# Fewer waits and copies in VectorE's attention loops, and two preparation blocks moved beside other work

## The chip, the cores and the metric

The kernel runs on one core of a Trainium2 chip. The metric is device microseconds of one execution. An execution of the kernel before took 5658.51 us as the median of three (5653.59 to 5661.25). Below, PE is TensorE, DVE is VectorE, ACT is ScalarE, POOL is GpSimd and SP is SyncE.

## What is computed

A graph network and dense layers over 6250 nodes of 256 values and 106250 edges (100000 random ones and a loop at each node), sorted by their target. The part that the change touches:

```python
def gat_layer(x, W, a_l, a_r, b, src, dst, num_nodes):
    heads, d = a_l.shape
    z = (x @ W).reshape(num_nodes, heads, d)
    el = jnp.einsum('nhd,hd->nh', z, a_l)
    er = jnp.einsum('nhd,hd->nh', z, a_r)
    e = el[src] + er[dst]
    e = jnp.where(e > 0, e, NEG_SLOPE * e)
    m = jax.ops.segment_max(e, dst, num_segments=num_nodes)
    ex = jnp.exp(e - m[dst])
    s = jax.ops.segment_sum(ex, dst, num_segments=num_nodes)
    alpha = ex / s[dst]
    out = jax.ops.segment_sum(z[src] * alpha[:, :, None], dst, num_segments=num_nodes)
    return out + b[None, :, :]
...
h = gat_layer(node_feats, W1, al1, ar1, b1, src, dst, N)      # two heads of 128
h = jax.nn.relu(h.reshape(N, HEADS * HID))
out = gat_layer(h, W2, al2, ar2, b2, src, dst, N)             # one head of 256
...
x = x + _L0_gnn_ref(_layernorm(x, axis=-1), src, dst, ...)    # the first residual
x_mid = (x @ W_x + b_x).reshape(B, N, H, D).transpose(0, 2, 1, 3)
temp = jnp.clip(temperature, 0.1, 5.0)
slice_weights = jax.nn.softmax((x_mid @ W_slice + b_slice) / temp, axis=-1)
```

Behind it come the slice attention, two rounds of sums over the edges with normalization and dense layers, and a last dense layer.

## The kernel before

The nodes are 49 tiles (`NB`) of 128 rows. The edges are cut into 128-row steps by target tile, eight to a group (`GS`), 110 groups (`NG`). Every stage is a block of its own, in which each engine has a list of instructions in written order, tied by semaphores; at a block's end all engines meet in a barrier. The stages in order, with the line of each function's work:

- `plan_steps` and `gat1_tables`: plan, normalized rows times the first weight, table rows to HBM.
- `spread_attention` for two heads (L834 on): the smallest logit, and each step's target logits spread over the partitions by PE (L880), copied out of PSUM by DVE (L854) and split in bfloat16 parts (L860 to L866).
- `edge_pass` "e1" for two heads: the first pass.
- `gat2_tables`: first `add_attention_columns` (L814 on), a block of its own: SP loads the second weight and its two attention vectors (L796, L798), DVE multiplies and adds them up into two more columns of the weight (L808, L810). Then `weight_sums` (L1299 loads the bias; L1307 and L1309 invert the sums), then the dense loop (L1270 on).
- `spread_attention` and `edge_pass` "e2" for one head: the second pass.
- `first_residual`: `weight_sums`, and `row_moments`, a loop over 49 tiles in unrolled sevens: SP loads a tile of x (L1331), POOL adds the bias (L1327), DVE scales the sums and adds (L1323) and takes statistics (L710), ACT stores (L1334). `finish_moments` follows (L718 to L739).
- `slice_logits`, a block of its own: SP loads five weights (L1358), PE multiplies the head weights by the slice weight (L1365, L1369), DVE widens the bias, clips and inverts the temperature (L1375 to L1378) and scales the products (L1383 to L1388). Then `slice_weights` (L750 is its first DVE instruction).

In an edge pass one step of the loop is a slot `s`; all engines run `unrolled` loops of four slots (`RING`) a turn, with a backward branch on each engine (L63). In slot `s` DVE works on three groups at once: for group `s-1` it takes the maxima of the turned logits from PSUM (L1041), copies known values (L1046) and the kept maximum (L1048), lifts (L1051), and goes on in small instructions to the clipped exponent (L1128); for group `s+1` it builds the selection matrices (L987) and lifts the gathered terms (L997); for group `s-2` it adds PE's eight products into the target rows (L1027, `add(0)` to `add(7)`), with the small instructions between. PE transposes the masked logits (L1153), multiplies (L1168) and picks target values (L1191); ACT masks (L1217), scales by the weights (L1240) and takes exponents (L1234, L1251); POOL gathers eight times 128 rows a slot (L965) into a ring of four groups; SP loads the steps' targets. The wait for a semaphore stands in the instruction itself where there is room for it, and else in an instruction ahead of it.

## Time and profile before

| | |
|---|---|
| median of the runs | 5658.51 us (5653.59 to 5661.25) |
| profiled execution | 5661.47 us, span 5659.5 us |
| busy: PE, DVE, ACT, POOL | 3804.1, 3856.7, 2117.0, 3494.1 us |
| first pass | about 186 to 1490 us |
| block of the attention columns | 1490 to 1499.6 us |
| second pass | about 1600 to 2724 us |
| first residual with statistics | 2724 to 2795 us |
| block of the slice logits | 2795 to 2815 us |

No engine is busy over the whole span (DVE 68%, PE 67%), since the stages have different bounds. The shares of the span therefore say little; each stage is read by itself, from what ends the idle time of its engines.

### The profile page before, as it was taken

What the parts mean: (1) busy time and instruction counts of PE and PEld (TensorE: products, weight loads), DVE (VectorE), ACT (ScalarE), POOL (GpSimd) and SP (SyncE); (2) the same over time, 40 slices, a digit from 0 to 9 for tenths busy, and PEclk for the clock granted to TensorE, in tenths of its full rate; (3) what the DMA queues carried; (4) which work ended last, traced back from release to release, by engine and by line L of the source; (5) the groups of instructions that cost most, each with busy time, mean ns of one, the idle gap of its engine ahead of it and who ended that gap; (6) DMA issues with size and microseconds to landing.
All of it is one profiled execution on the core that took longest, in us unless ns stands there. A gap on an engine that the chain in (4) does not pass through costs nothing. (4 is left out here: it accounts for less than half of the span.)

```text
span 5659.5 us, 87365 instructions
## 1 busy us (share of the span) xinstructions
PE 3804.1 (67%) x19039; PEld 2687.7 (47%) x19039; DVE 3856.7 (68%) x11085; ACT 2117.0 (37%) x6995; POOL 3494.1 (62%) x3697
## 2 busy tenths in 40 slices
PE   5566666777656777677398666666667566666657
PEld 3455555555434444444245444444445344444445
DVE  6688888888868888888686655555553455555556
ACT  0588888888546555555131000000003000000004
POOL 1566666666157777777331477777771777777762
PEclk7789888888979998999698878878887777777779
DMA  3344444444244444444302533333332333333332
GB/s 99 106 116 118 115 114 115 112 115 115 72 116 131 131 132 132 130 131 131 103 0 58 151 105 105 105 105 105 105 105 70 108 105 104 105 105 105 105 89 94
DMA packets 285943, 603.81 MB, mean 107 GB/s; under 512 B 70680, under 2 KB 143702, under 8 KB 285735
## 3 DMA queue, kind: packets, MB, share of 16 engines
q0 software_dynamic: 169600, 466.20, 30.3%
q1 hardware_dynamic: 95658, 116.40, 6.9%
q10 hardware_dynamic: 20476, 19.28, 1.0%
q14 instruction: 181, 1.47, 0.1%
q8 instruction: 28, 0.46, 0.0%
HBM read 555.40 MB, written 46.21 MB: 106 GB/s over the span
## 5 line engine op out<-in xcount | busy, mean ns | idle before, releaser
L965 POOL DMA_INDIRECT work<-rows_gat,idx_ring x1760 | 1674.1, 951 | 937.0 <-issue 480.1
L1853 POOL DMA_INDIRECT work<-rows_gin,gin_idx x1764 | 1672.6, 948 | 797.1 <-issue 673.1
L1971 PE MATMUL psum<-work,hot 128*128 128x257 f32 (+1 forms) x3528 | 1261.3, 520 | 800.5 <-DMA work<-rows_gin,gin_idx 401.4
L1912 DVE SCALAR_TENSOR_TENSOR arena<-arena,step_same,psum 128x257 f32 (+1 forms) x1764 | 848.8, 481 | 951.5 <-PE psum L1971 735.5
L1971 PEld LDWEIGHTS psum<-work,hot 128*128 128x128 f32 x3528 | 879.5, 264 | 1150.4 <-issue 570.1
L1168 PE MATMUL psum<-arena,hot 128*128 128x258 f32 (+1 forms) x3520 | 1089.9, 438 | 261.1 <-DVE arena L1027 197.8
L1027 DVE SCALAR_TENSOR_TENSOR arena<-arena,psum 128x129 f32 (+1 forms) x2640 | 956.5, 389 | 167.4 <-PE psum L1168 83.5
L1217 ACT ACTIVATE arena<-hot,arena 128x128 f32<-128x128 f32 x2640 | 794.0, 387 | 535.7 <-DVE arena L997 495.2
L1168 PEld LDWEIGHTS psum<-arena,hot 128*128 128x128 f32 x3520 | 655.2, 209 | 559.2 <-DVE arena L1027 322.4
L1240 ACT ACTIVATE arena<-work,arena 128x129 f32<-128x129 f32 (+1 forms) x2640 | 891.7, 425 | 13.0 <-ACT arena L1234 4.7
L1153 PE MATMUL psum<-ident,arena 128*128 128x128 f32 x2640 | 489.2, 342 | 466.1 <-DVE arena L1041 327.1
L1153 PEld LDWEIGHTS psum<-ident,arena 128*128 128x128 f32 x2640 | 388.2, 177 | 592.6 <-issue 309.9
L2052 ACT ACTIVATE arena<-psum,er_steps 128x128 f32 (+1 forms) x196 | 61.7, 365 | 1107.4 <-PE psum L2009 555.0
L1041 DVE TENSOR_REDUCE arena<-psum 128x8 f32<-128x1024 f32 (+1 forms) x440 | 399.3, 949 | 70.7 <-issue 70.0
L1864 DVE TENSOR_TENSOR hot<-psum,step_dst 128x1152 f32<-128x1152 f32 x196 | 264.2, 1349 | 12.2 <-issue 12.0
L987 DVE TENSOR_TENSOR hot<-psum,step_dst 128x1024 f32<-128x1024 f32 x220 | 269.3, 1224 | 0.1
L1191 PEld LDWEIGHTS psum<-arena 128*128 128x128 bf16 x5280 | 158.8, 97 | 118.4 <-DVE arena L1086 99.8
L2037 ACT ACTIVATE er_steps<-psum 128x256 f32<-128x256 f32 x98 | 36.4, 371 | 463.1 <-PE psum L1994 463.1
L1191 PE MATMUL psum<-arena 128*128 128x4 bf16 (+1 forms) x5280 | 166.7, 164 | 51.5 <-DVE arena L1086 51.3
L997 DVE TENSOR_SCALAR arena<-work,low 128x16 f32<-128x16 f32 (+1 forms) x220 | 67.0, 305 | 178.6 <-DMA work<-rows_gat,idx_ring 176.1
L2036 ACT ACTIVATE er_parts<-psum 1x128 f32<-1x128 f32 x49 | 13.1, 267 | 396.2 <-PE psum L1996 396.2
L618 PE MATMUL psum<-hot,work 128*128 128x260 f32 (+2 forms) x588 | 156.4, 391 | 0.0
(299 smaller groups left out, 3534.1 us busy)
## 6 DMA issues: line engine op xcount, KB each, us to landing
arena<-dl_rows SPq DMA_DIRECT2D x220, 256.0 KB
work<-rows_gin,gin_idx POOLq DMA_INDIRECT x1764, 2.8
work<-rows_gat,idx_ring POOLq DMA_INDIRECT x1760
rows_gat<-work SPq DMA_DIRECT2D x49, 130.0 KB, 1.9
rows_gat<-work SPq DMA_DIRECT2D x49, 129.0 KB, 2.1
rows_gin<-arena ACTq DMA_DIRECT2D x49, 128.5 KB, 3.5
x_rows<-arena ACTq DMA_DIRECT2D x49, 128.0 KB, 2.4
work<-x_rows SPq DMA_DIRECT2D x49, 128.0 KB, 3.5
```

What stands on the lines that cost most here:

```text
L965: nc.gpsimd.indirect_dma_start(ring[:, c, j], None, table, bass.IndirectOffsetOnAxis(ap=idx_ring[:, c, j:j + 1], axis=0)).then_inc(rows_in ...
L987: nc.vector.tensor_tensor(pick[:, q], iota_ps.unsqueeze(1).to_broadcast([P, GS, P]), core.step_dst[:, cols(g, GS)].unsqueeze(2).to_broadca ...
L1027: nc.vector.scalar_tensor_tensor(own, own, keep, sums(j)[:, h * unit:(h + 1) * unit], ALU.mult, ALU.add).then_inc(added[j], 1)
L1041: nc.vector.tensor_reduce(top.rearrange("p j h -> p (j h)")[:, a * (G4 // 2):(a + 1) * (G4 // 2)], turned[:, (c - 1) % TURNED].rearrange(" ...
L1153: last = nc.tensor.transpose(turned[:, c % TURNED, n * P:(n + 1) * P], masked[:, j, h], core.ident[:])
L1168: nc.tensor.matmul(sums(j), pick[:, (c - 2) % RING, j], rhs, start=True, stop=True)\
L1191: last = nc.tensor.matmul(at_edge[:, j], pick_t[:, (c + 1) % 2, j], known[:, (c + 1) % 2, i, j], start=(i == 0), stop=(i == 2))
L1217: last = nc.scalar.activation(masked[:, j, h], pick[:, q, j], ACT.Copy, scale=lift[:, q, j, h:h + 1])
L1240: last = nc.scalar.activation(weighted[:, r, j, h * unit:(h + 1) * unit], ring[:, (c - 2) % RING, j, h * unit:(h + 1) * unit], ACT.Copy, s ...
L1853: nc.gpsimd.indirect_dma_start(ring[:, c, j], None, table, bass.IndirectOffsetOnAxis(ap=idx_ring[:, c, j:j + 1], axis=0)).then_inc(rows_in ...
L1912: nc.vector.scalar_tensor_tensor(own, own, same[:, j:j + 1], sums(j), ALU.mult, ALU.add)\
L1971: nc.tensor.matmul(sums(j), pick[:, c % 2, j], ring[:, c, j], start=True, stop=True)\
```

## The change

Three things, in the order in which they run.

The second weight's attention columns move from their own block into the first `spread_attention`. SP loads there into a new tile, `w2_wide`; DVE does the products behind its two copies of the turned values and ahead of the spread ones. The vectors' place in `work` moves, so that it is free there. `gat2_tables` starts with `weight_sums`.

In `edge_pass` DVE loses the waits that others imply (for `sums_done`, `masked_set`, `edge_done` twice, `scale_set`, `weight_set`), and `kept_max` becomes one row of 17 values a head in place of two of nine, so that the copy of the last kept maximum to the other half (L1048) is left out in every second slot. The body of one turn is 283 instructions on DVE in place of 302 in the first pass, and 212 in place of 231 in the second, waits counted.

`slice_logits` becomes the class `SliceLogits`, whose parts run inside the first residual's `row_moments`: ACT issues the five loads ahead of its stores, PE multiplies, DVE widens the bias behind the seventh tile and scales the products behind the last one.

```diff
-def add_attention_columns(nc, core, w, vecs, heads, wk):
-
-    with ExitStack() as st:
-        w_in, = sems(nc, st, "w_in")
-        block = st.enter_context(nc.Block())
-
-        @block.sync
-        def _(sp):
-            load_attention(core, sp, w, vecs, wk, w_in)
...
-def spread_attention(nc, core, heads):
+def spread_attention(nc, core, heads, w2=None, vecs2=None):
...
+        if w2 is not None:
+            @block.sync
+            def _(sp):
+                load_attention(core, sp, w2, vecs2, core.w2_wide, w_in)
...
             last.then_inc(er_copied, 1)
+            if w2 is not None:
+                attention_columns(nc, core, dve, 1, core.w2_wide, w_in)
...
-                ge(dve, sums_done[GS - 1], g - RING + 1)
...
-                ge(dve, masked_set, 2 * (g - RING + 1))
...
-                    ge(dve, edge_done, s - 2)
                     nc.vector.tensor_copy(known[:, r, :, :, 0:heads].rearrange("p i j h -> p i h j"),
                                           core.er_parts[:, :, 0:heads, cols(gm, GS)])
-                    nc.vector.tensor_copy(kept_max[:, r, :, 0:1], kept_max[:, 1 - r, :, GS:GS + 1])
+                    if r == 0:
+                        nc.vector.tensor_copy(kept_max[:, :, 0:1], kept_max[:, :, 2 * GS:2 * GS + 1])
 
...
-                    ge(dve, edge_done, s - 1)
...
-                    nc.vector.tensor_tensor(kept_max[:, r, :, 1:GS + 1], part[0], part[1], ALU.add)\
-                        .then_inc(kept_set, 1)
+                    kept = kept_max[:, :, r * GS + 1:(r + 1) * GS + 1]
+                    nc.vector.tensor_tensor(kept, part[0], part[1], ALU.add).then_inc(kept_set, 1)
...
-                    ge(dve, scale_set, s - 1)
                     nc.vector.tensor_tensor(drop.rearrange("p j h -> p h j"), drop_a.rearrange("p j h -> p h j"),
-                                            kept_max[:, r, :, 1:GS + 1], ALU.subtract).then_inc(fall_set, 1)
+                                            kept, ALU.subtract).then_inc(fall_set, 1)
 
                     dve.wait_ge(edge_done, s)
...
-                    ge(dve, weight_set, s - 1)
...
-def gat2_tables(nc, core, w2, al2, ar2, b1, table):
-
-    wk = core.hot[:, 0:2, 0:D + 2]
+def gat2_tables(nc, core, b1, table):
+
+    wk = core.w2_wide
...
-    add_attention_columns(nc, core, w2, (al2, ar2), 1, wk)
     weight_sums(nc, core, "s1", H1, inv, b1, bias, rows)
...
+                if beside is not None and isinstance(s, int) and s == DEEP - 1:
+                    beside.widen_bias(dve)
             unrolled(dve, NB + last, DEEP, slot, DEEP, 7)
+            if beside is not None:
+                beside.scale_maps(dve)
...
+            if beside is not None:
+                beside.load_weights(act)
...
+    def load_weights(self, act):
+        for t, a in self.sources:
+            act.dma_start(t, a).then_inc(self.weights_in, 16)
+
+    def map_weights(self, pe):
+        nc, bank = self.nc, self.core.bank
+        pe.wait_ge(self.weights_in, 80)
+        for k in range(2):
...
+                nc.tensor.matmul(bank(k)[:, h * NSL:(h + 1) * NSL], self.wx[:, h, k * P:(k + 1) * P], self.ws,
+                                 start=True, stop=True)
+        pe.wait_ge(self.bias_wide_set, 1)
+        for h in range(NH):
+            last = nc.tensor.matmul(bank(2)[:, h * NSL:(h + 1) * NSL], self.bx_wide[:, h], self.ws, start=True, stop=True)
+        last.then_inc(self.maps_done, 1)
+
+    def widen_bias(self, dve):
+        nc = self.nc
+        dve.wait_ge(self.weights_in, 80)
+        nc.vector.tensor_copy(self.bx_wide, self.bx.unsqueeze(2).to_broadcast([DH, NH, P])).then_inc(self.bias_wide_set, 1)
+        nc.vector.tensor_scalar(self.inv_t, self.inv_t, 0.1, 5.0, ALU.max, ALU.min)
+        dve.drain()
+        nc.vector.reciprocal(self.inv_t, self.inv_t)
+
+    def scale_maps(self, dve):
+        nc, bank = self.nc, self.core.bank
+        dve.drain()
+        dve.wait_ge(self.maps_done, 1)
+        wide = self.inv_t.unsqueeze(2).to_broadcast([P, NH, NSL])
+        for k in range(2):
+            nc.vector.tensor_tensor(self.wl[:, k].rearrange("p (h g) -> p h g", h=NH),
+                                    bank(k).rearrange("p (h g) -> p h g", h=NH), wide, ALU.mult)
+        nc.vector.tensor_tensor(self.biased, bank(2).rearrange("p (h g) -> p h g", h=NH),
+                                self.bs.unsqueeze(1).to_broadcast([P, NH, NSL]), ALU.add)
+        dve.drain()
+        nc.vector.tensor_tensor(self.bl.rearrange("p (h g) -> p h g", h=NH), self.biased, wide, ALU.mult)
```

DVE in the first pass, the second reduce of a turn up to the scan, before. The names e1_... are the pass's semaphores:

```order
L1041 TENSOR_REDUCE arena<-psum 128x8 [waits e1_turned_done]
L84 REGISTER_ALU
L1046 ISA [waits e1_edge_done]
L1046 COPY arena<-er_parts 128x3x2x8
L1048 COPY arena<-arena 128x2
L1050 REGISTER_ALU
L1051 ISA [waits e1_top_read]
L1051 SCALAR_TENSOR_TENSOR arena<-arena,low,er_steps 128x16
L987 ISA [waits e1_sums_done7]
L987 TENSOR_TENSOR hot<-psum,step_dst 128x1024
```

And the same stretch now:

```order
L1045 TENSOR_REDUCE arena<-psum 128x8 [waits e1_turned_done]
L1049 ISA
L1049 COPY arena<-er_parts 128x3x2x8
L1054 REGISTER_ALU
L1055 ISA [waits e1_top_read]
L1055 SCALAR_TENSOR_TENSOR arena<-arena,low,er_steps 128x16
L993 ISA
L993 TENSOR_TENSOR hot<-psum,step_dst 128x1024
```

The copy, a register instruction and two waits are gone; the instructions that carried the waits stay, as they set registers.

DVE in the first spreading, from the turned values to the split, before:

```order
L849 COPY work<-psum 49x128
L854 COPY er_steps<-psum 128x896 [waits er_spread] x2
L860 CAST er_parts<-er_steps 128x1792
L862 TENSOR_TENSOR work<-er_steps,er_parts 128x1792
L864 CAST er_parts<-work 128x1792
```

And now, with the loads' semaphore `w2_in`:

```order
L854 COPY work<-psum 49x128
L823 TENSOR_TENSOR work<-w_wide,work 128x256 [waits w2_in]
L825 TENSOR_REDUCE w_wide<-work 128x1
L823 TENSOR_TENSOR work<-w_wide,work 128x256
L825 TENSOR_REDUCE w_wide<-work 128x1
L823 TENSOR_TENSOR work<-w_wide,work 128x256
L825 TENSOR_REDUCE w_wide<-work 128x1
L823 TENSOR_TENSOR work<-w_wide,work 128x256
L825 TENSOR_REDUCE w_wide<-work 128x1
L861 COPY er_steps<-psum 128x896 [waits er_spread] x2
L867 CAST er_parts<-er_steps 128x1792
```

Eight instructions and a wait for the loads stand ahead of the copies of PE's spread values.

## Rows read from the trace of the kernel before

**Rows 1.** Groups by line, DVE, first pass: count | busy, mean ns | idle
```profile
L1027 DVE SCALAR_TENSOR_TENSOR arena<-arena,psum 128x129 f32 x1474 | 447.5, 343 | 73.9 <-PE psum L1168 66.3 <-issue 4.2
L1041 DVE TENSOR_REDUCE arena<-psum 128x8 f32<-128x1024 f32 x184 | 216.0, 1215 | 64.1 <-issue 64.1
L987 DVE TENSOR_TENSOR hot<-psum,step_dst 128x1024 f32<-128x1024 f32 x92 | 112.7, 1225 | 0.0
```

**Rows 2.** DVE timeline, start of a turn: start us, us, operation
```profile
475.73 2.35 DVE L1041 TENSOR_REDUCE arena<-psum 128x8 f32<-128x1024 f32 x2 [2.61 <-issue]
...
478.11 0.16 DVE L1048 COPY arena<-arena 128x2 f32<-128x2 f32 x1
478.23 0.23 DVE L1051 SCALAR_TENSOR_TENSOR arena<-arena,low,er_steps 128x16 f32<-128x16 f32 x1
```

**Rows 3.** DMA queue of instructions: 335.6:1410.6, 479:482, 497:500, 518:520.2; packets, MB
```profile
q14 instruction: 116, 0.95, 0.3%
...
q14 instruction: 1, 0.01, 0.6%
...
q14 instruction: 1, 0.01, 0.7%
...
q14 instruction: 1, 0.01, 0.9%
```

**Rows 4.** Two turns of the loop: busy per engine, granted clock, DMA
```profile
520.30:564.90 44.60, 28.84 (x224) 21.32 (x224) 40.25 (x146) 39.64 (x141) 30.03 (x32) 0.96 0.43 118
564.90:612.40 47.50, 34.51 (x224) 26.98 (x224) 40.37 (x145) 39.79 (x141) 30.74 (x33) 0.82 0.41 114
```

**Rows 5.** ScalarE in a step of the short turn, in order of time
```profile
544.21 0.22 ACT L1234 ACTIVATE arena<-arena 128x16 f32<-128x16 f32 x1 [0.52 <-DVE arena L1128]
```

**Rows 6.** Gathers of the second pass: durations, first and last start
```profile
L965 POOL DMA_INDIRECT work<-rows_gat,idx_ring x712: 942/947/1213, 1799.1 to 2694.1; - x178
```

**Rows 7.** The same on POOL's timeline
```profile
2001.98 0.95 POOL L965 DMA_INDIRECT work<-rows_gat,idx_ring  x1 [0.30 <-issue]
2003.23 0.95 POOL L965 DMA_INDIRECT work<-rows_gat,idx_ring  x1 [0.30 <-issue]
```

**Rows 8.** All engines between the first pass and the second tables
```profile
1490.12 0.39 SPq L796 DMA_DIRECT2D hot<-L_gnn_W  x1
...
1495.48 0.42 DVE L808 TENSOR_TENSOR work<-hot,work 128x256 f32<-128x256 f32 x1 [5.64 <-DMA work<-L_gnn_ar]
...
1499.62 0.33 SPq L1299 DMA_DIRECT2D hot<-L_gnn_b  x1
```

**Rows 9.** All engines in the first spreading
```profile
169.02 0.25 DVE L841 TENSOR_REDUCE work<-el 128x1 f32<-128x98 f32 x1 [2.24 <-PEq L573]
...
174.74 1.09 DVE L854 COPY er_steps<-psum 128x896 f32<-128x896 f32 x1 [3.44 <-PE psum L880]
...
177.73 1.09 DVE L854 COPY er_steps<-psum 128x896 f32<-128x896 f32 x1 [1.89 <-PE psum L880]
```

**Rows 10.** All engines from the residual's last tile to the slice weights
```profile
2789.41 0.94 DVE L710 BATCH_NORM_STATS2 moments<-arena 128x6 f32<-128x256 f32 x2
...
2792.68 0.25 DVE L718 TENSOR_TENSOR moments<-moments 128x49 f32<-128x49 f32 x1 [2.33 <-PEq L648]
...
2795.18 0.75 SPq L1358 DMA_DIRECT2D work<-w_xt  x1
...
2801.42 0.69 DVE L1375 COPY work<-work 64x1024 f32<-64x1024 f32 x1 [6.49 <-DMA work<-temperature]
...
2811.97 1.29 DVE L1383 TENSOR_TENSOR hot<-psum,work 128x512 f32<-128x512 f32 x2 [9.52 <-PE psum L1369]
...
2814.93 1.95 DVE L750 TENSOR_SCALAR work<-arena,moments 128x256 f32<-128x256 f32 x3 [0.31 <-PEq L1349]
```

**Rows 11.** The residual's POOL additions, one line's view
```profile
L1327 POOL TENSOR_TENSOR work<-work,hot x49: 718/723/952, 2729.4 to 2787.4; 128x256 f32<-128x256 f32 x49
...
  DMA work<-x: 56.2, 35
```

More of the change, by code:

```diff
@@ L640, in _, with row_moments @@
                 sp.wait_ge(stored[r], 16 * ((NB + 3 - r) // 4))
-def row_moments(nc, core, name, steps, rows, load=None, store=None, side=None):
+def row_moments(nc, core, name, steps, rows, load=None, store=None, side=None, beside=None):
     last = len(steps)
@@ L668, in slot, with _ @@
                     dve.drain()
+                if beside is not None and isinstance(s, int) and s == DEEP - 1:
+                    beside.widen_bias(dve)
             unrolled(dve, NB + last, DEEP, slot, DEEP, 7)
+            if beside is not None:
+                beside.scale_maps(dve)
+        if beside is not None:
+            @block.tensor
+            def _(pe):
+                beside.map_weights(pe)
         if side is not None:
@@ L698, in slot @@
                 store(act, s).then_inc(kept[c], 16)
+            if beside is not None:
+                beside.load_weights(act)
             if store is None:
@@ L801, in attention_columns @@
 def attention_columns(nc, core, dve, heads, wk, w_in):
-    prod = core.work[:, 2 * D:4 * D]
+    prod = core.work[:, ATTENTION_AT + 2 * D:ATTENTION_AT + 3 * D]
     dve.wait_ge(w_in, 48)
@@ L908, in edge_pass @@
         run_max = take(2 * heads * (GS + 1)).rearrange("p (r h j) -> p r h j", r=2, h=heads)
-        kept_max = take(2 * heads * (GS + 1)).rearrange("p (r h j) -> p r h j", r=2, h=heads)
+        kept_max = take(heads * (2 * GS + 1)).rearrange("p (h j) -> p h j", h=heads)
         known = take(6 * G4).bitcast(BF16).rearrange("p (r i j n) -> p r i j n", r=2, i=3, j=GS)
@@ L1309, in _, with first_residual @@
             nc.vector.reciprocal(inv, inv)
-def first_residual(nc, core, x, b2, x1_rows):
+def first_residual(nc, core, x, b2, x1_rows, beside):
     inv = core.hot[:, 3, 0:NB].rearrange("p (b h) -> p b h", b=NB)
@@ new lines, in first_residual, with __init__ @@
+    row_moments(nc, core, "x1", (own_part,), place, load, store, add_bias, beside)
+class SliceLogits:
+    def __init__(self, nc, core, stack, w_xt, b_x, w_slice, b_slice, temp, wl, bl):
+        at = DEEP * D
+        self.nc, self.core, self.wl, self.bl = nc, core, wl, bl
+        self.wx = core.work[0:DH, at:at + NH * D].rearrange("c (h k) -> c h k", h=NH)
+        at += NH * D
+        self.ws, self.bx = core.work[0:DH, at:at + NSL], core.work[0:DH, at + NSL:at + NSL + NH]
+        at += NSL + NH
+        self.bx_wide = core.work[0:DH, at:at + NH * P].rearrange("c (h p) -> c h p", h=NH)
+        at += NH * P
+        self.bs, self.inv_t = core.work[:, at:at + NSL], core.work[:, at + NSL:at + NSL + NH]
+        at += NSL + NH
+        self.biased = core.work[:, at:at + NH * NSL].rearrange("p (h g) -> p h g", h=NH)
+        self.sources = ((self.wx, w_xt.rearrange("(h c) k -> c h k", h=NH)), (self.ws, w_slice), (self.bx, b_x),
+                        (self.bs, b_slice.partition_broadcast(P)), (self.inv_t, temp.partition_broadcast(P)))
+        self.weights_in, self.bias_wide_set, self.maps_done = sems(nc, stack, "weights_in bias_wide_set maps_done")
+    def load_weights(self, act):
[5 more added lines that the diff above has]
+        for k in range(2):
+            for h in range(NH):
+                nc.tensor.matmul(bank(k)[:, h * NSL:(h + 1) * NSL], self.wx[:, h, k * P:(k + 1) * P], self.ws,
[23 more added lines that the diff above has]
+        nc.vector.tensor_tensor(self.bl.rearrange("p (h g) -> p h g", h=NH), self.biased, wide, ALU.mult)
@@ L2231, in gnn_program @@
         gat1_tables(nc, core, rows1)
[L2232 removed]
+        spread_attention(nc, core, H1, a["L0_gnn_W2"], (a["L0_gnn_al2"], a["L0_gnn_ar2"]))
         edge_pass(nc, core, "e1", rows1, ROW1, H1, True)
[L2234 removed]
+        gat2_tables(nc, core, a["L0_gnn_b1"], rows2)
         spread_attention(nc, core, 1)
         edge_pass(nc, core, "e2", rows2, ROW2, 1, True)
[L2237 removed]
         wl = core.hot[:, 0].rearrange("p (k n) -> p k n", k=2)
         bl = core.hot[:, 1, 0:NH * NSL]
[L2241 removed]
+        with ExitStack() as logits:
+            beside = SliceLogits(nc, core, logits, a["w_xt"], a["b_xt"], a["L0_ffn_W_slice"], a["L0_ffn_b_slice"],
+                                 a["temperature"], wl, bl)
+            first_residual(nc, core, a["x"], a["L0_gnn_b2"], x1_rows, beside)
         total = slice_weights(nc, core, wl, bl)
```

63 lines of the change are left out of this document (6 added, 57 removed).

## The prediction, made before the changed kernel ran

> **What bounds the kernel now.** I read the busy time by stage first, then, in each stage that the diff touches, what ended VectorE's (DVE's) idle time, and then the stretches of timeline around the moved blocks. The kernel is a row of stages with a barrier between blocks, so each stage has its own bound.
>
> The *first attention pass* (two heads) is a loop of four steps a turn. In 1075 us of it stand 184 halves of the L1041 reduce, so 92 steps, 23 turns, 46.7 us a turn [rows 1]. DVE idles there for two things: 64.1 us in front of L1041, ended by nothing that the profile shows ("issue"), and 66.3 us in front of the L1027 additions, for TensorE (PE) [rows 1]. The first is one stall a turn: in the turn shown L1041 starts at 475.73 after 2.61 us with nothing to wait for [rows 2]. The instruction queue says why: 116 fetches in the same stretch, five a turn [rows 3]. In the turn that starts at 472.8 one comes right behind the backward branch, one behind the restart, and one each at 480.6, 498.4 and 519.2 [rows 3]. Laid against the program (one body is 302 instructions, waits and drains counted) the last three fall where DVE's sequencer passes positions 17, 145 and 273: a boundary every 128 instructions. So the body lies in four blocks of code, a fifth is fetched ahead when the fourth is entered, and the first is gone when the branch wants it. The second pass's body (231 instructions) touches three such blocks and has no instruction fetch at all in its loop.
> The second wait depends on PE's clock. The turn from 520.3 took 44.6 us at a granted clock of 0.96, the next 47.5 us at 0.82 [rows 4]; 23 turns in 1075 us are then a mix of about 6 short and 17 long. In the long ones the transposes and products run partly at 1.2 GHz, and DVE waits for PE in front of the first addition of each step; in the short ones DVE itself is late.
>
> The *second pass* (one head) is bound by GpSimd (POOL). Its gathers start 1.25 us apart with 0.95 us of work and 0.30 us of issue, and no semaphore between them; 712 of them, 89 steps, take 895 us [rows 6, 7]. Eight a step are 10.0 us at that spacing, and a step takes 10.06. DVE waits for the rows there.
>
> *Between the passes* is a block by itself for the second weight's attention columns: weights asked for at 1490.12, first product at 1495.48, next block's first DMA at 1499.62 [rows 8]. *Behind the first residual* is another for the slice logits, from 2795.18 to 2814.93 [rows 10].
>
> **The change, part by part.**
> 1. *Attention columns out of their block: -9.5 us.* The bias DMA L1299 would go out at 1490.1 instead of 1499.6 [rows 8]; what follows it keeps its length.
> 2. *The same work in the first spreading: +1.7 us.* SP issues three DMAs as that block starts (169.0, L841 stands at 169.02 [rows 9]); DVE starts the columns 5.4 us later, as in [rows 8], so at 174.4, and needs 3.9 us (4.14 from the first product to L1299, less 0.25 of barrier), until 178.3. The two L854 copies behind them now start at 174.74 and 177.73, each when PE has its product [rows 9]; they would start at about 178.4 and 179.4. The second one, on which all that follows hangs, is 1.7 us late. PE's products cover the rest. Bounds: 0 if the weights land 2 us sooner, +3.9 if the columns hide behind nothing.
> 3. *Slice logits out of their block: -19.7 us* (2814.93 less 2795.25, where the next block could start) [rows 10].
> 4. *The same work beside the residual.* PE's 48 products (10 us) have no other PE work there, and more than 50 us of room. DVE's L1374 to L1377 come after the seventh tile: 1.1 us of DVE. The residual's pace is that of the x loads (49 POOL additions start in 58 us, 1.18 a tile, and they waited for DMA 35 times [rows 11]), so I take +0.6, between 0 and 1.1. The weights need 6.2 us from first issue to use [rows 10], about 2733.4, and are wanted at about 2736: no wait, +2 at worst. They are 0.57 MB, as much as 4.5 tiles of x; if they displace x tile for tile that is +5.3 us, if the engines have room 0. POOL idles between the loads and the loads are spread, so I take +2.0. ScalarE issues them ahead of its stores: some 3 us (0.75 for the first [rows 10]), while its first store has to wait for DVE anyway. Last, DVE scales the maps behind its last statistics, which end at 2790.35: 2.7 us as now (2811.97 to 2814.93, less 0.25 of barrier), to 2793.1, while the block now ends with its stores just before L718 at 2792.68, a barrier's 0.3 earlier: +0.8 [rows 10]. Together +3.4, bounds 0 and +9.
> 5. *Bodies shortened, first pass.* 19 instructions fewer in 302: two copies, fifteen waits and three register instructions, and one register instruction more. A copy, L1048, costs 0.11 us from start to start [rows 2]; 55 in the pass would be 6 us if DVE were late everywhere. It stands ahead of the step's first addition, so in long turns it only lengthens the wait for PE; of the two that go in a short turn one stands in the step that waits there too. That leaves one copy in some 7 turns, -0.8. The waits removed had been reached before; DVE's sequencer runs ahead during instructions of 0.16 to 1.2 us, and the engine shows no idle time at L987, in front of which one of them stands [rows 1], so 0. *The stall stays.* In the changed program the loop starts 8 instructions further on and is 283 long: boundaries at 9, 137 and 265. 265 is still inside, the body still lies in four blocks, the fifth is still fetched, now about 17 instructions ahead of the branch instead of 29. ScalarE could not gain much either: it waits only 0.52 us for DVE in a step of a short turn [rows 5].
> The Trainium skill (Runtime: NRT & Kernel Launch, "Instruction fetch mechanics") has an engine hold two blocks of 256 instructions and fetch again when a taken branch leaves them. By that rule alone a body of 283 stalls only if it starts in the last 26 places of a block, and one of 302 in the last 45; the trace agrees that a branch out of what is held stalls, and shows the fetches every 128 instructions [rows 3]. The sum with the rule in place of the positions would be the rival A below.
> 6. *Second pass: 0.* 19 fewer as well, but POOL sets the pace; at best the 0.06 us over the floor in each of 110 steps, -6.
>
> Sum: -9.5 + 1.7 - 19.7 + 3.4 - 0.8 = **-24.9 us**. The profiled execution took 5661.5 (span 5659.5), 3.0 above the median of the runs; 5661.5 - 24.9 = 5636.6, or **5633.5** beside the median 5658.5.
>
> **What could move it inside the forecast.** The mix of short and long turns depends on how a turn falls against the clock's changes, and a turn shortened by 0.1 us may fall otherwise. All short would be -19 turns of 2.9 (26 turns in the pass), -55; all long +20. I take no shift, and let the range reach some way to both.
>
> **Rivals.**
> *A, the stall goes*: the first block is overwritten only when the fifth has landed, and that fetch is now asked for nearer to the branch, or the loop stands otherwise than I count. Then 26 x 2.6 = -68, and with PE no longer idle for 5 us at each turn most turns are short: 4 x 10.2 = 41 a turn, -150 at most, while POOL's 10.0 a step is a floor of 40. About -68 to -130 on top: near 5535. Against it: the fifth block is asked for in both programs, and in this trace every turn of this loop stalls. 10%. The Trainium skill's blocks of 256 (same page and section) would make it likelier, as 283 seldom leaves two of them.
> *B, the moved stages are not hidden*: if the columns cost 3.9, the seventh tile 1.1, the x loads lose 5.3 and the tail 2.7, the sum is -17.0; with 6 to 20 us of longer turns in the first pass it is -11 to +3, about 5655. 7%.
> *C, slower*: in the first pass the missed block now queues behind the fifth one's fetch, which is still under way, and position 9 comes before the second block is there. Restart comes 1.8 us after a fetch has begun. If each of 26 turns paid all of that, +47: 5681. It decides from 36 / 26 = 1.4 us a turn on. Against it: the fifth is asked for more than 1 us ahead of the branch, and DVE works 2.3 us on L1041 before it needs position 9. 3%.
> *Forecast*: 80%.
>
> **How the numbers follow.** Range 5600 to 5650: below, more short turns (12 of the 19) with the second pass at its floor in part; above, the costs of parts 2 and 4 at their upper ends with a few more long turns. Outside are A and most of B and C. Of differences within 0.2% (11 us) a measurement of this kernel can't tell. Faster by over 0.2%: 80 + 10, less 1 for a forecast that ends high, 0.89; within 0.2%: 0.08; slower: 0.03.
>
> **What would show each step.** No L798 between the passes, L1299's DMA right behind the last addition; L861 copies late by 1.7 us; no block behind the residual, its last POOL addition 1 to 4 us later after the start; in the first pass L1045 idle for about 2.6 us once a turn and five fetches a turn; turns of 44.5 and 47.5 us; the second pass at 10.0 to 10.1 a step. I am wrong in the main if the first pass is shorter by more than 55 us (A), or its stall is longer than 4 us (C).

## The result, and the profile after

The changed kernel takes **5586.15 us** (5581.84 to 5593.0), a ratio of **0.9876** [0.9861, 0.9891] to the kernel before on the same chip (5657.32). That is 71 us less; 25 were forecast and the range ended at 5600. The profiled span went from 5659.5 to 5582.9.

Cut at the same events of both traces, the 76.6 us of the span come from:

| stretch | before, us | after, us | difference | forecast |
|---|---|---|---|---|
| start to the first reduce of the first pass | 208.7 | 209.1 | +0.4 (the spreading itself +1.4) | +1.7 |
| first attention pass, to the addition ahead of its last reduce | 1264.1 | 1216.5 | **-47.6** | -0.8 |
| on to the last addition of the second pass | 1250.9 | 1236.1 | -14.8 (-9.5 the block, about -5 the pass) | -9.5 |
| residual: first POOL addition to the map of moments (L718, now L730) | 63.3 | 71.3 | **+8.0** | +3.4 |
| on to the first slice weights (L750, now L762) | 22.3 | 2.6 | -19.7 | -19.7 |
| the rest | 2844.6 | 2841.7 | -2.9 | 0 |

(The 5.6 us between the second pass and the residual are the same in both.)

The additions and the reduce of the first pass, as VectorE's groups by line in 330:1385 (count, then busy time and mean, then idle time and what ended it); they answer to [rows 1]:
```profile
L1031 DVE SCALAR_TENSOR_TENSOR arena<-arena,psum 128x129 f32 x1515 | 456.0, 343 | 30.7 <-PE psum L1166 28.8 <-issue 0.5
L1045 DVE TENSOR_REDUCE arena<-psum 128x8 f32<-128x1024 f32 x190 | 223.2, 1216 | 64.9 <-issue 64.9
```
The stall is there as before: 64.9 us in front of the reduce, ended by nothing that the profile shows. The wait for PE fell from 66.3 us to 28.8.

VectorE's timeline at the start of a turn (start, length, operation), for [rows 2]:
```profile
469.46 2.36 DVE L1045 TENSOR_REDUCE arena<-psum 128x8 f32<-128x1024 f32 x2 [2.64 <-issue]
472.32 0.24 DVE L1055 SCALAR_TENSOR_TENSOR arena<-arena,low,er_steps 128x16 f32<-128x16 f32 x1 [0.33 <-issue]
```
The same stall of 2.6 us. The copy that stood between them is gone, and in its place are 0.33 us of nothing; position 9 of the body, where the second block of code begins, now lies there.

The instruction queue in 330:1385 (packets, MB, share), for [rows 3]:
```profile
q14 instruction: 120, 0.98, 0.3%
```
Still five fetches a turn.

The same stretch as a window (length; busy time and instructions of PE, PE's loads, DVE, ACT and POOL; granted clock, DMA share, GB/s):
```profile
330.00:1385.00 1055.00, 691.95 (x5288) 513.70 (x5287) 948.50 (x3359) 938.15 (x3315) 716.00 (x758) 0.95 0.43 120
```
The granted clock is 0.95, near the 0.96 of the short turn of [rows 4]. Taken turn by turn (25 from branch to branch), before had 9 turns under 45.5 us and the changed kernel has 24. That is the 48 us: 15 turns, some 3.3 us each. These are counts of one profiled execution of each kernel, as are all counts of turns below.

The first spreading, for [rows 9]:
```profile
167.97 0.25 DVE L846 TENSOR_REDUCE work<-el 128x1 f32<-128x98 f32 x1 [2.34 <-PEq L574]
...
173.28 0.42 DVE L823 TENSOR_TENSOR work<-w_wide,work 128x256 f32<-128x256 f32 x1 [3.33 <-DMA work<-L_gnn_ar]
...
176.76 0.42 DVE L825 TENSOR_REDUCE w_wide<-work 128x1 f32<-128x256 f32 x1
177.09 2.08 DVE L861 COPY er_steps<-psum 128x896 f32<-128x896 f32 x2
```
The columns take 3.9 us, and both copies stand behind them in one piece, with no wait for PE between them.

Between the passes, for [rows 8]:
```profile
1440.00 2.27 DVE L1031 SCALAR_TENSOR_TENSOR arena<-arena,psum 128x129 f32 x8 [0.25 <-PE psum L1166]
...
1442.54 0.34 SPq L1296 DMA_DIRECT2D hot<-L_gnn_b  x1
```
The bias goes out behind the last addition.

The residual, for [rows 10] and [rows 11]:
```profile
2665.28 0.73 ACTq L1357 DMA_DIRECT2D work<-w_xt  x1
...
2667.36 0.72 POOL L1324 TENSOR_TENSOR work<-work,hot 128x256 f32<-128x256 f32 x1 [34.85 <-DMA work<-x]
...
2671.89 2.27 POOL L1324 TENSOR_TENSOR work<-work,hot 128x256 f32<-128x256 f32 x3 [3.80 <-DMA work<-x]
...
2734.57 0.94 DVE L722 BATCH_NORM_STATS2 moments<-arena 128x6 f32<-128x256 f32 x2
2735.65 1.29 DVE L1385 TENSOR_TENSOR hot<-psum,work 128x512 f32<-128x512 f32 x2
...
2738.66 0.25 DVE L730 TENSOR_TENSOR moments<-moments 128x49 f32<-128x49 f32 x1 [0.36 <-PEq L649]
2741.22 1.02 DVE L762 TENSOR_SCALAR work<-arena,moments 128x256 f32<-128x256 f32 x2 [0.32 <-PEq L743]
```
The second tile's addition waits 3.80 us for its x, while the slice weights are under way; before, it came 0.68 us after the first. L1385 follows the statistics without a wait, so PE's products were ready, and the next block comes 2.56 us behind L730.

### The profile page after: what moved, and what is told of

It reads as the page before. It is cut to its first block and busy times, and to the rows that moved or that the text cites. A ratio compares the mean times of both kernels' runs of the same rounds, so it can differ in the third digit from the quotient of the medians.

```text
span 5582.9 us, 86319 instructions
## 1 busy us (share of the span) xinstructions
PE 3724.8 (67%) x19039; PEld 2615.6 (47%) x19039; DVE 3839.9 (69%) x10975; ACT 2112.7 (38%) x6995; POOL 3487.0 (62%) x3697
## 5 line engine op out<-in xcount | busy, mean ns | idle before, releaser
L1166 PE MATMUL psum<-arena,hot 128*128 128x258 f32 (+1 forms) x3520 | 1058.6, 427 | 246.7 <-DVE arena L1031 187.9
L1166 PEld LDWEIGHTS psum<-arena,hot 128*128 128x128 f32 x3520 | 633.0, 203 | 538.3 <-DVE arena L1031 315.0
L1151 PE MATMUL psum<-ident,arena 128*128 128x128 f32 x2640 | 441.5, 315 | 472.9 <-DVE arena L1045 323.6
L1151 PEld LDWEIGHTS psum<-ident,arena 128*128 128x128 f32 x2640 | 341.1, 161 | 604.4 <-issue 318.7
L1478 POOL TENSOR_TENSOR work<-work 128x512 f32<-128x512 f32 (+1 forms) x49 | 64.2, 1310 | 144.0 <-DVE work L1448 144.0
```

Source lines behind the costliest of these rows:

```text
L1151: last = nc.tensor.transpose(turned[:, c % TURNED, n * P:(n + 1) * P], masked[:, j, h], core.ident[:])
L1166: nc.tensor.matmul(sums(j), pick[:, (c - 2) % RING, j], rhs, start=True, stop=True)\
```

## The experiments

**What the numbers are.** The theory from the forecast was that the stall hangs on blocks of 128 instructions, and that the rest is edits and moved stages. So three things are told of each kernel beside its time: how many instructions VectorE's loop body has and at which place of a block it starts (before: 302, 111; the change: 283, 119; places are counted from the program; the distances between kernels are exact, while all of them together may be one or two off), how many of 25 turns are short, and the mean stall. The stall in this table is the idle time in front of a turn's first reduce, as the timeline shows it, as a mean of the 25 turns; the expectations quote a count of the same stall that is 0.04 to 0.1 us higher (2.75 where the table has 2.70, 3.84 for 3.74). "First pass" goes from the first reduce to the addition ahead of the last one, 17 to 18 us before the pass ends. "Into the fourth" is how many instructions the branch stands behind the start of the fourth block.

| kernel | body / place | into the fourth | stall, us | short of 25 | first pass, us | ratio |
|---|---|---|---|---|---|---|
| passes_only | 283 / 103 | 2 | 3.74 | 0 | 1295.9 | 1.0037 [1.0022, 1.0052] |
| waits_only | 285 / 104 | 5 | 3.42 | 0 | 1294.2 | 1.0035 [1.0023, 1.0046] |
| passes_shift8 | 283 / 111 | 10 | 3.02 | 0 | 1294.5 | 1.0043 [1.0030, 1.0057] |
| copies_only | 300 / 110 | 26 | 2.82 | 11 | 1256.3 | 0.9984 [0.9974, 0.9994] |
| before | 302 / 111 | 29 | 2.80 | 9 | 1264.1 | 1 |
| copies_shift9 | 300 / 119 | 35 | 2.84 | 14 | 1248.4 | 0.9951 [0.9927, 0.9975] |
| before_shift8 | 302 / 119 | 37 | 2.81 | 14 | 1245.9 | 0.9947 [0.9927, 0.9967] |
| waits_shift15 | 285 / 119 | 20 | 2.74 | 14 | 1246.1 | 0.9964 [0.9951, 0.9977] |
| copy_back | 285 / 120 | 21 | 2.75 | 17 | 1239.5 | 0.9904 [0.9882, 0.9926] |
| **after** | 283 / 119 | 18 | 2.70 | 24 | 1216.5 | 0.9876 [0.9861, 0.9891] |
| after_late | 283 / 119 | 18 | 2.67 | 23 | 1219.9 | 0.9877 [0.9861, 0.9894] |
| passes_shift16 | 283 / 119 | 18 | 2.66 | 25 | 1211.9 | 0.9908 [0.9892, 0.9925] |
| before_shift16 | 302 / 127 | none | 0.06 | 25 | 1153.7 | 0.9809 [0.9792, 0.9826] |
| before_shift24 | 302 / 135 | none | 0.06 | 25 | 1152.7 | 0.9810 [0.9793, 0.9826] |
| moves_only | 302 / 127 | none | 0.07 | 25 | 1151.8 | 0.9771 [0.9757, 0.9786] |
| after_shift16 | 283 / 135 | none | 0.06 | 24 | 1157.9 | 0.9747 [0.9729, 0.9766] |
| late_shift16 | 283 / 135 | none | 0.06 | 25 | 1158.4 | 0.9765 [0.9746, 0.9783] |

The turns of one kernel depend on the execution as well: the four of before_shift8 lie between 5614.87 and 5636.36 us, and its profiled one is the longest; so is that of copies_shift9 (5652.74 beside a median of 5640.11). Differences of a few short turns between two kernels are therefore not told apart, while 0 and 23 to 25 are.

**One part of the change alone.** copies_only keeps the one copy in two; waits_only drops the six waits that other waits imply; passes_only does both. None has the moved stages.
```diff
-                    nc.vector.tensor_copy(kept_max[:, r, :, 0:1], kept_max[:, 1 - r, :, GS:GS + 1])
+                    if r == 0:
+                        nc.vector.tensor_copy(kept_max[:, :, 0:1], kept_max[:, :, 2 * GS:2 * GS + 1])
```


> The kernel before with only the kept maxima in one row, so that the copy is left out in every second slot; every wait stays. Theory (the 0.1 us that a copy takes out of a turn decides whether a turn stays short, 44.5 us at a granted clock near 0.95, or falls back to long ones of 47.5): nearly all turns of the first pass short, the pass 40 to 50 us shorter, ratio to before 0.991 to 0.993. Rival (the waits did it, by the time DVE's sequencer spends on them): ratio 0.999 to 1.000, 6 to 9 short turns in 25 as before.


```diff
-                ge(dve, sums_done[GS - 1], g - RING + 1)
-                ge(dve, masked_set, 2 * (g - RING + 1))
...
-                    ge(dve, edge_done, s - 2)
...
-                    ge(dve, scale_set, s - 1)
```


> The kernel before with only the six waits removed; both copies stay. Theory of the copies: as before, 6 to 9 short turns, ratio 0.998 to 1.000. Rival (the waits): nearly all turns short, ratio 0.991 to 0.993. Where both give part, the turns are shortened by both and any 0.1 us is enough.

> The kernel before with the edits inside the edge pass alone, no block moved. Both theories: nearly all turns short, the pass some 48 us shorter, ratio near 0.991; with the moved blocks worth 25 to 29 us this gives the changed kernel's 0.9876. By my count the turn's body lies in four blocks of code, the fourth holding only its last two instructions: if blocks are counted as I did the stall of 2.6 us stays (turns 44.4); if the first block is given up only when the fifth has landed, the stall goes here and turns are near 41.7 (ratio near 0.98).


All three expectations of the time missed. The copies give 0.9984, 8 us in the first pass, with two more short turns. The waits and the two together make the kernel **slower** than before, 1.0035 and 1.0037: no turn is short. VectorE's groups of passes_only in 330:1410:
```profile
L1025 DVE SCALAR_TENSOR_TENSOR arena<-arena,psum 128x129 f32 x1445 | 437.3, 344 | 80.8 <-PE psum L1163 75.5 <-issue 3.7
L1039 DVE TENSOR_REDUCE arena<-psum 128x8 f32<-128x1024 f32 x180 | 211.5, 1216 | 86.1 <-issue 86.1
```
The window holds 23 stalls, so one is 3.7 us, 0.9 more than before. The fewer waits also shorten what stands ahead of the loop: it starts at place 103 instead of 111, and its branch comes 2 instructions after the fourth block was entered. In the turn whose branch is at 476.90 the instruction queue starts a fetch at 477.56, behind the branch, and the next one at 478.83; in the turn of [rows 2], whose branch is at 472.77, the first of these came at 470.98, 1.8 us ahead of it, and the next at 473.76, 1.0 us behind it.

**The same edits where the change has them.** Idle drains of VectorE ahead of the loop move it; they run once and change no result.
```diff
             nc.vector.tensor_copy(iota_ps, core.iota_col[:])
             dve.drain()
+            if heads == 2:
+                for _n in range(16):
+                    dve.drain()
             select(0, 0, 0)
```


> The kernel before with the edits inside the edge pass alone, and 16 idle instructions ahead of the loop, so that its 283 instructions start at the same place of a block (119) as in the changed kernel. Theory (the place of the code sets how long the stall at the backward branch is, and with the stall the turns fall short or long): stall 2.75 us instead of 3.84, nearly all turns short, ratio to before 0.991 to 0.993. Rival (the moved blocks did it, by where in the clock's changes the pass begins): long turns as in the passes alone, ratio 1.003.

> The kernel before with 8 idle instructions ahead of the loop, so that only the place of its 302 instructions changes, to that of the changed kernel (119). The branch then stands 37 instructions behind the fourth block's start in place of 29. Theory of work per turn (waits and copies matter): 9 to 11 short turns, ratio 0.999 to 1.001. Rival (the place alone): nearly all short, ratio 0.991.


passes_shift16 is passes_only with 16 drains, before_shift8 is the kernel before with 8; both stand at place 119, as the change does. The same source edits that cost 0.4% at place 103 now stand at 0.9908, every turn short. But 8 drains in the kernel before, with nothing edited, are worth 0.5% too; their 14 short turns lie between the theory's 9 to 11 and the rival's nearly all.

**Each half of the edits at that place**, with 15 and 9 drains:

> The kernel before with the six waits removed (body 285) and 15 idle instructions, so that it starts at place 119 as the changed kernel. Theory (fewer waits, fewer copies and the place each make more turns short): more short turns than the 14 in 25 with the place alone and fewer than the 25 with both, as 17 with the copy put back: ratio 0.991 to 0.994. Rival (waits cost nothing, as I had them): 14, ratio 0.995.

> The kernel before with only the kept maxima in one row (body 300) and 9 idle instructions, place 119. Theory: 16 to 22 short turns in 25, ratio 0.991 to 0.994. Rival (the copy costs nothing since the step waits for PE anyway): 14, ratio 0.995.


Neither half gives more than the place alone, as the rivals had it: 14 short turns in all three, at ratios of 0.9951, 0.9964 and 0.9947 that aren't told apart. Only both together give 25.

**The copy put back** in the changed kernel, into a target that nothing reads:
```diff
                     if r == 0:
                         nc.vector.tensor_copy(kept_max[:, :, 0:1], kept_max[:, :, 2 * GS:2 * GS + 1])
+                    else:
+                        nc.vector.tensor_copy(spare, kept_max[:, :, 2 * GS:2 * GS + 1])
```


> The changed kernel with a copy of the same size put back where the change left one out (its target is unused), so that DVE has the old work per turn and only the waits are fewer; body 285, one place further. Theory of the copy (0.1 us a step decides): 5 to 12 short turns, 5605 to 5625 us, ratio 0.991 to 0.994. Rival (the waits and the place decide): as the changed kernel, ratio 0.9876.


Two short copies a turn, and the short turns fall from 24 to 17, the time rises by some 15 us; that lies between the theory's 5 to 12 turns and the rival's 24. The two kernels also differ by a place and by two instructions of the body. By step, the copy itself costs less than 0.1 us: the third step of a short turn takes 10.09 us in the change, 10.17 in before.

**The edits at before's own place**, passes_only with 8 drains:

> The shortened bodies alone, with 8 idle drains of VectorE ahead of the first pass's loop, so that it stands at place 111, exactly where the loop of before stands (body 283; the branch comes 10 instructions after the start of the fourth block). If the edits themselves shorten a turn by the copy's 0.1 us and nothing else, and place counts only through the stall: stall between 2.75 (seen at 17) and 3.46 (seen at 5), about 3.1 us, which cancels most of it; turns mixed, 5 to 15 of 25 short, first pass 1245 to 1275 us, ratio 0.995 to 1.002. Rival, the edits alone make all turns short wherever the loop stands: 25 short, 1212 us, ratio 0.991. Rival, slower as at place 103: no short turn, 1295 us, 1.003.


1.0043, no short turn, with a stall only 0.2 us longer than before's: the theory's 5 to 15 short turns missed, and the last rival came. Its window, and that of passes_shift16, both in 330:1280:
```profile
330.00:1280.00 950.00, 686.09 (x4462) 534.63 (x4460) 797.09 (x2827) 792.61 (x2786) 601.99 (x637) 0.82 0.40 112
```
```profile
330.00:1280.00 950.00, 619.58 (x4779) 459.90 (x4780) 856.80 (x3028) 846.34 (x2990) 646.73 (x684) 0.96 0.43 120
```
The two differ by eight idle instructions that run once. The first is at a granted clock of 0.82 over the whole stretch, with a stall of 3.02 us; the second at 0.96, with 2.66. The same window of passes_only:
```profile
330.00:1280.00 950.00, 642.04 (x4434) 494.05 (x4432) 796.40 (x2822) 791.56 (x2782) 606.54 (x637) 0.87 0.41 112
```
It has no short turn either and the longest stall, but a granted clock of 0.87, as before has with 9 short turns. The clock of the stretch alone doesn't give the length of the turns.

**The block rule itself.** If the fourth block is what evicts the first, a loop that starts at the beginning of a block and needs three of them has no stall.

> The changed kernel with 16 idle instructions (drains) ahead of the first pass's loop on DVE, so that by my count its 283 instructions start at place 7 of a block of 128 and lie in three blocks in place of four. Theory of the blocks: no stall at L1045, no instruction fetches for DVE inside the loop, a turn some 2.6 to 3 us shorter, near 41.6, 26 of them: 5510 to 5520 us, ratio to before near 0.975. Rival (the length alone decides, or blocks of 256): the stall stays, ratio 0.9876 as the changed kernel.

> The kernel before with 24 idle instructions ahead of the loop: by my count its 302 instructions then lie in three blocks of code. Theory of the blocks: no stall, no instruction fetches in the loop, a turn 2.6 us or more shorter, first pass near 1150 us, ratio to before 0.975 to 0.985; with the moved blocks' 18 us and the shorter work per turn it comes near the changed kernel without stall (0.975). Rival (a body over 256 or over 300 instructions stalls wherever it stands): ratio 0.995 to 1.0 as with 8 idle instructions.

> The kernel before with 16 idle drains ahead of the first pass's loop: body 302, place 127, branch 45 instructions after the fourth block's start. The partner of moves_only. Going by place 119 (0.9947, 14 short turns), the stall stays at 2.85 us and there are 9 to 16 short turns: 1240 to 1264 us, ratio 0.994 to 1.0. If a place further on makes ever more turns short: over 18, 1235 us, 0.992.


Confirmed, in both bodies: the stall and the fetches are gone in all kernels at places 127 and 135. The DMA queues of after_shift16 in 330:1280 hold no instructions at all:
```profile
q0 software_dynamic: 34334, 95.28, 37.1%
q1 hardware_dynamic: 12816, 23.34, 8.3%
```
and VectorE's groups of before_shift16 in the same stretch:
```profile
L1027 DVE SCALAR_TENSOR_TENSOR arena<-arena,psum 128x129 f32 x1440 | 433.4, 344 | 35.4 <-PE psum L1171 34.8
L1041 DVE TENSOR_REDUCE arena<-psum 128x8 f32<-128x1024 f32 x182 | 214.0, 1218 | 1.3
```
The 64 us of stall in 1075 us are 1.3 us in 950. A turn is 42.1 us in the mean, 2.4 less than a short one and 5.6 less than a long one, and it is a mix as well. Two turns of before_shift16, one of each kind:
```profile
500.00:541.00 41.00, 27.72 (x224) 19.97 (x224) 39.98 (x145) 39.77 (x141) 29.94 (x32) 1.00 0.46 127
582.00:626.00 44.00, 31.57 (x224) 24.33 (x224) 40.00 (x145) 39.52 (x139) 30.70 (x33) 0.88 0.44 122
```
Of its 25 turns 17 take 41 us, at the full clock, and 8 some 44.5. The expectation for before_shift16 was that the stall stays, as place 127 still leaves one instruction in the old block by the count. It went. Either all places are one higher than counted, as they may be, and the body starts right at a block, or the rule is not quite this one; at place 135 the two agree.
The Trainium skill (Runtime: NRT & Kernel Launch, "Instruction fetch mechanics") speaks of two pages of 256 instructions and of a fetch when a branch leaves them. What the trace shows is fetches of 8 KB (116 for 0.95 MB), the last three of a turn at positions 17, 145 and 273 of the body, 128 instructions apart [rows 3]. Which kernels stall does not decide between the two. The places here are counted within a block of 128: if the loop of before starts at 111 of a page of 256, its 302 instructions lie in two pages, and by the page's rule nothing would stall where 2.80 us were measured; if it starts at 239, it reaches a third page, and then that rule and four held blocks of 128 give a stall for the same twelve kernels. No run tells which of the two it is.

**The moved stages alone**, with the pass as it was before:

> The two moved stages (columns and logits) with the attention pass as it was before (body 302, place 127: the branch comes 45 instructions after the start of the fourth block). The attention block is gone (-9.5 + 1.4), the slice logits' block is gone (-19.7), the residual is 8 us longer: -19.8 beyond whatever the pass does. If the pass's turns depend on body and place alone, the first pass is that of before_shift16 within 3 us and this kernel is 18 to 20 us under it. If the moved stages also account for the short turns (through the clock that they leave), the first pass has over 20 short turns here, 1220 us, and not in before_shift16: ratio 0.988.


Against before_shift16 at the same place: 5531.6 and 5553.1, -21.5 us, and the same first pass within 2 us. Neither of the two has the stall, so they don't tell whether the moved stages have a part in the short and long turns of a kernel that has it; passes_shift16 without the stages and the change with them do, with 25 and 24 short turns at the same place. The moved stages have no part in the turns. At place 119, after against passes_shift16 is -18 by the ratios (0.0032 of 5657). Forecast for them together: -24.1.

**The weights asked for later.** ScalarE asks for the slice weights behind its seventh store instead of ahead of the first, and VectorE widens the bias at a later tile. after_late is that alone; late_shift16 has the 16 drains too.
```diff
-                if beside is not None and isinstance(s, int) and s == DEEP - 1:
+                if beside is not None and isinstance(s, int) and s == NB - 6:
                     beside.widen_bias(dve)
...
-            if beside is not None:
-                beside.load_weights(act)
+                if beside is not None and isinstance(s, int) and s == DEEP - 1:
+                    beside.load_weights(act)
```


> The changed kernel with the slice logits' weights asked for behind ACT's seventh store and the bias widened near the end; the first pass is untouched. Theory: the residual stage takes 65 us in place of 71.3 as its second tile no longer waits, all else the same: 5580 us, ratio 0.9865. Rival: the same 5586.

> The changed kernel with the 16 idle instructions, and the slice logits' weights asked for by ACT behind its seventh store in place of ahead of the first, with the bias widened near the end. Theory (of the 8.0 us by which the residual stage grew about 4.5 came from weights that held up the second to seventh tile of x): the second POOL addition no longer waits 3.8 us, 2 to 5 us less than the changed kernel with 16 idle instructions (5522.3): 5517 to 5520, ratio 0.974. Rival (bytes cost the same wherever they move): the same time within 1 us.


POOL's additions of after_late by line, and the same line of after: count, durations, first and last start, then what ended the idle time:
```profile
L1324 POOL TENSOR_TENSOR work<-work,hot x49: 716/724/1017, 2672.7 to 2732.3; 128x256 f32<-128x256 f32 x49
...
  DMA work<-x: 56.3, 30
```
```profile
L1324 POOL TENSOR_TENSOR work<-work,hot x49: 716/722/1169, 2667.4 to 2732.7; 128x256 f32<-128x256 f32 x49
...
  DMA work<-x: 63.2, 37
```
The stretch from the first to the last addition goes from 65.3 to 59.6 us, and the wait for x back to the 56 of [rows 11]. The stage is 66.4 instead of 71.3 us; with the 16 drains it is 65.0 in late_shift16 and 67.8 in after_shift16. One trace each measures this stage roughly: it takes 62.8 to 66.0 us in the eleven kernels that have the weights in a block of their own, and 67.8 to 71.3 in the four that ask for them ahead of the first store. The wait of the second tile is clear of that: its addition starts 3.7 to 4.5 us behind the first in these four, and 0.7 in all others. The whole kernel is the same within its interval, 0.9877 against 0.9876: 5 us are less than a measurement of it tells apart, and the profile's rest of the program was 2.6 us longer that time. With the drains the medians differ by 2.5 us the way the theory had it, and the ratios by 0.0018 the other way, within their intervals; that pair doesn't decide either.

**The fastest**: after_shift16 at 5522.29 us and late_shift16 at 5519.84, under before (by 2.4 to 2.5%) and under the change (by 1.1 to 1.3%). The two aren't told apart, nor is moves_only (5531.6) by its ratio.

## Why the prediction missed, point by point

**The step that failed** is in *What could move it inside the forecast*: "I take no shift". The mix of short and long turns was priced at -55 if all became short and +20 if all became long, and then left at zero, with a range that held 12 of the 19. The change came out with 24 of 25 short, -48 us, and the time lies below the range. The term's ground, that a turn "may fall otherwise", gave no reason for zero; it was also read from a mix of about 6 short in 23, where the trace has 9 in 25. The runs show that both ends of that term are real: the same edits gave 0 short turns at places 103 and 111, and 25 at place 119. Once both edits are in, every kernel that still had the stall sat at one end of the term or the other, and none between.

What the edits of the pass are worth, by place, from the first pass alone:

| place | without the edits | with them | edits |
|---|---|---|---|
| 111 | before 1264.1 | passes_shift8 1294.5 | +30 |
| 119 | before_shift8 1245.9 | passes_shift16 1211.9 | -34 |
| 135, no stall | before_shift24 1152.7 | after_shift16 1157.9 | +5 |

So of the 48 us, 18 are the 8 places by which the change pushes the loop on (16 further for the moved columns, less 8 for the waits that go ahead of the loop), and the rest is the edits at that place. These are single profiles: by the ratios the place alone is worth 30 us (before_shift8) and the edits at place 119 another 22, so the split is rough, and the sign of each is not. The direct gain is less than 0.1 us in a step. Without the stall the first pass is 4 to 7 us longer with the edits (two kernels against three), while the whole kernel is not told apart from moves_only.

*Why turns go one way or the other* is not shown. By kernel there is an order: bodies with both edits had 23 to 25 short turns at a mean stall of 2.66 to 2.70, and none at 3.02 and 3.74; the others had 9 to 17 at 2.74 to 2.84, and waits_only none at 3.42. Turn by turn the order breaks down. In the change four short turns stand behind stalls of 2.87 to 2.92 us, while all eight turns of passes_shift8 behind stalls of 2.85 to 2.90 are long; in before a stall of 3.09 stands ahead of a short turn and one of 2.61 ahead of a long one. Nor does the granted clock of the stretch follow the stall (0.83 at 3.42, 0.87 at 3.74, 0.82 at 3.02). And in before_shift8 the stall is 2.95 us ahead of long turns and 2.69 ahead of short ones, so that a mean can be longer because the turns are long. No run changed the stall with code and place kept; the cause of the mix stays open, as does why waits and copies each alone at place 119 did nothing.

**Part 1**, the block between the passes, -9.5: right. **Part 2**, +1.7: right in its mechanism and nearly its size, +1.4; the columns started at 173.28, 5.3 us behind the first reduce as taken from [rows 8].

**Part 3**, -19.7: right. **Part 4**, +3.4 with a bound of 9: the term for the x loads was mis-sized. It was +2.0, on the ground that POOL idles between the loads; the second tile alone waited 3.80 us, and the stage was 8.0 us longer with 0.8 of it the tail, as forecast (4.5 to 8.0 us longer over the four kernels that ask for the weights there). Taken "tile for tile" (5.3), as its own upper bound did, the sum is 0.6 + 5.3 + 0.8 = 6.7, near the 8.0. after_late shows that it is when the loads are asked for: later, the stage is 3.1 us over before, tail and seventh tile among it.

**Part 5**: the copy -0.8 and the waits 0 fell with the mix. *The stall stays*: right, with five fetches a turn, boundaries at 9, 137 and 265, and the branch 18 instructions into the fourth block. **Part 6**, 0 with -6 at best: about -5 in the profile of the change, but before and its three copies with idle instructions, whose second pass is the same code, already spread over 4.8 us there; so nothing is shown beyond zero.

**Rival A** did not come, since the loop stayed in four blocks; before_shift16 and before_shift24 show that its price was near: -110 us in the first pass against the -68 to -130 it was given. **Rival B** came by half: the moved stages were worth -19.8 us by the traces, between the -24.1 of parts 1 to 4 and the -16.2 of the rival, as the residual's +8.0 is near its 9.1 and the columns' +1.4 is not near its 3.9. It did not decide the result. **Rival C** did not come in the change, but passes_only is it: the branch comes as the fifth block is being asked for, the stall is 0.9 us longer, and the kernel slower than before; that the missed block queues behind that fetch fits the order of the fetches and no more. Its threshold was set at 1.4 us a turn; with the turns going long as well, 0.2 us (passes_shift8) was enough.

## What to carry to other kernels

Count VectorE's loop body and its start in blocks of 128 instructions, and look for instruction fetches inside the loop: idle instructions ahead of it that let it fit three blocks gave 1.9% here, more than the whole change. Without that, an edit to the body, or to anything ahead of it on that engine, is an edit to the stall, and must be tried at two or three places before it is called good or bad: the same edits of the pass cost 30 us at one place, gained 22 to 34 at the next, and cost 5 where there was no stall. Where a term can end at either of two values far apart and nothing says which, a forecast between them needs a range that holds both.

## What the runs showed of the hardware

- VectorE's loop of 283 to 302 instructions stalled 2.7 to 3.7 us at each backward branch in the twelve kernels in which it touches four blocks of 128 by the count, with five fetches of 8 KB a turn; in the five in which it fits three (the two at place 127 only if all places are one higher), 0.06 us and no fetch. The stall was longest when the branch came right behind the start of the fourth block (3.74 us at 2 instructions, 3.42 at 5, 3.02 at 10, 2.7 to 2.8 from 18 on).
- In front of L1055, where position 9 and so a block boundary lies, the change shows 0.33 us of idle time that before does not have there; that a late block causes it is read from the place alone.
- 0.57 MB of weights asked for just ahead of a stream of 128 KB tiles delayed the second tile by 3.8 us in the change, and by 3.0 to 3.9 in the four kernels that do so. Asked for seven tiles later, they left the second addition 0.68 us behind the first.
- The granted clock of the same stretch was 0.82 or 0.96 in two kernels that differ by eight idle instructions of VectorE, run once.
